# Weight casts moved from GpSimd to ScalarE, with five weight slots in place of six, in an eight-core recurrent and mixture-of-experts layer

## The diff under test

The f32 to bf16 casts of the staged weights leave GpSimd, where they were 8 instructions of 128x512 (4 of 128x1024 for a down matrix), for ScalarE, where each is one `activation` of 128x4096 with Copy. What waits for a cast waits for ScalarE's semaphore. The arena goes from six slots to five, given out in turn (m % 5); a cast waits for the matmuls that read matrix m-5, in place of the matrix six back in the list. The space goes to silu buffers of their own for each of the four column blocks (two before, with a wait for the product in the second half), to four buffers for the squares in the layer norm, and to rows `rA` and `rB` of their own. The last stage's second silu buffer moves from `t1_sb` to `silu_sb`.

```diff
-        warena = sb("warena", [128, 6 * 4096], BF16)
+        warena = sb("warena", [128, 5 * 4096], BF16)
...
-        _mf = m_em[:, :].bitcast(F32)
-        rA = _mf[0:1, 0:TB]
-        rB = _mf[0:1, TB:2 * TB]
+        rA = sb("rA", [1, TB], F32)
+        rB = sb("rB", [1, TB], F32)
...
-        x2 = sb("x2", [128, 2 * TB], BF16)
+        x2 = sb("x2", [128, 4 * TB], BF16)
...
-        silu_sb = sb("silu_sb", [128, 2 * TB], BF16)
+        silu_sb = sb("silu_sb", [128, 4 * TB], BF16)
...
-        def slot_of(m):
-            e, j = divmod(m, 3)
-            return (2 * e + j) % 4 if j < 2 else 4 + (e % 2)
...
-                    slot = slot_of(m)
+                    slot = m % 5
                 nch, wch = (8, 512) if kind == "gu" else (4, 1024)
                 if cast_last[0]:
-                    SY.wait(sgp, cast_last[0])
+                    SY.wait(ssc, cast_last[0])
                 else:
                     SY.wait(sv, PHASE_A_V)
                 SY.op("dma_start",
                       out=xt_buf[:, :].rearrange("p (c t) -> p c t", c=nch),
                       in_=src).inc(sx, 16)
                 n_sx += 1
-                G.wait(sx, 16 * n_sx)
+                SC.wait(sx, 16 * n_sx)
                 if retire_tkt:
-                    G.wait(spe, retire_tkt)
-                for c in range(nch):
-                    kk = G.op("tensor_copy",
-                              warena[:, slot * 4096 + c * wch:
-                                     slot * 4096 + (c + 1) * wch],
-                              xt_buf[:, c * wch:(c + 1) * wch])
-                CAST_T[m] = kk.inc(sgp, 1)
+                    SC.wait(spe, retire_tkt)
+                kk = SC.op("activation",
+                           warena[:, slot * 4096:(slot + 1) * 4096],
+                           xt_buf[:, 0:4096], AF.Copy)
+                CAST_T[m] = kk.inc(ssc, 1)
                 cast_last[0] = CAST_T[m]
...
                         SC.wait(spe, FILLS[ii])
-                        if ih == 1:
-                            SC.wait(sv, T1_PREV)
                         kk = SC.op("activation",
-                                   silu_sb[:, (ic % 2) * TB:(ic % 2 + 1) * TB],
+                                   silu_sb[:, ic * TB:(ic + 1) * TB],
                                    pb[ic % 2][:, :], AF.Silu)
...
                         if 4 <= m < 3 * (E + 1):
-                            wstage(m, RETIRE.get(m - 6))
+                            wstage(m, RETIRE.get(m - 5))
...
-            wstage("D0", RETIRE[3 * (E - 1)], src=dsrc[:, 0:4, :], kind="d", slot=2)
-            wstage("D1", RETIRE[3 * (E - 1) + 1], src=dsrc[:, 4:8, :], kind="d", slot=3)
+            wstage("D0", RETIRE[3 * E - 2], src=dsrc[:, 0:4, :], kind="d", slot=1)
+            wstage("D1", RETIRE[3 * E - 1], src=dsrc[:, 4:8, :], kind="d", slot=2)
...
-            g_bufs = [silu_sb[:, 0:2 * TB], t1_sb[:, 0:2 * TB]]
+            g_bufs = [silu_sb[:, 0:2 * TB], silu_sb[:, 2 * TB:4 * TB]]
```

More of the change, by code:

```diff
@@ L143, in build_nc @@
         x2fv = x2[:, :].bitcast(F32)
-        xbfv = xb[:, :].bitcast(F32)
         r_sb = x2fv[0:E, 0:TB]
-        r2_sb = xbfv[0:E, 0:TB]
+        r2_sb = x2fv[0:E, TB:2 * TB]
         ident = sb("ident", [128, 128], F32)
@@ L183, in dview @@
         def dview(k, oc):
-            o = (2 + k // 4) * 4096 + (k % 4) * 1024 + oc * 128
+            o = (1 + k // 4) * 4096 + (k % 4) * 1024 + oc * 128
             return warena[:, o:o + 128]
@@ L250, in gdma @@
                 src, kind = w_src(m)
-                slot = slot_of(m)
-                sem = sw[m]
+                slot = m % 4
                 if kind == "gu":
@@ L258, in gdma @@
                         "p (c d) -> p c d", c=4)
-                G.op("dma_start", out=dst, in_=src).inc(sem, 16)
+                G.op("dma_start", out=dst, in_=src).inc(sw[slot], 16)
+                slot_uses[slot] += 1
             for m in range(4):
@@ L336, in emit_tile @@
                          xt_c(c, W))
-                    k = V.op("tensor_tensor", x2[:, (c % 2) * TB:(c % 2) * TB + W],
+                    k = V.op("tensor_tensor", x2[:, (c % 4) * TB:(c % 4) * TB + W],
                              xt_c(c, W), xt_c(c, W), ALU.mult).inc(sv, 1)
@@ L349, in emit_tile @@
                     kk = T.op("matmul", pb[5][0:1, 0:W], onesc[:, :],
-                              x2[:, (c % 2) * TB:(c % 2) * TB + W],
+                              x2[:, (c % 4) * TB:(c % 4) * TB + W],
                               start=(c == 0), stop=(c == 7)).inc(spe, 1)
@@ L549, in down_group @@
                     else:
-                        T.wait(sgp, CAST_T[m])
+                        T.wait(ssc, CAST_T[m])
                 for pr in (2 * half, 2 * half + 1):
@@ L558, in down_group @@
                             kk = T.op("matmul", pb[bank][:, :],
-                                      wslot(slot_of(3 * e2 + 2), kk4, oc, "d"),
+                                      wslot((3 * e2 + 2) % 5, kk4, oc, "d"),
                                       ibuf2[:, kk4 * TB:(kk4 + 1) * TB],
@@ L606, in emit_step @@
                             T.op("matmul", pb[bank][:, :],
-                                 wslot(slot_of(3 * e), c, ic, "gu"),
+                                 wslot((3 * e) % 5, c, ic, "gu"),
                                  xnT_c(c, off, TB),
@@ L611, in emit_step @@
                             kk = T.op("matmul", pb[2 + bank][:, :],
-                                      wslot(slot_of(3 * e + 1), c, ic, "gu"),
+                                      wslot((3 * e + 1) % 5, c, ic, "gu"),
                                       xnT_c(c, off, TB),
@@ L636, in emit_step @@
                                   t1_sb[:, ic * TB:(ic + 1) * TB],
-                                  silu_sb[:, (ic % 2) * TB:(ic % 2 + 1) * TB],
+                                  silu_sb[:, ic * TB:(ic + 1) * TB],
                                   pb[2 + ic % 2][:, :], ALU.mult)
                     T1 = kk.inc(sv, 1)
-                    T1_PREV = T1
                     lastv[0] = lastv[1] = lastv[2] = lastv[3] = T1
@@ L697, in emit @@
                     if tb == 0 and pr == 0:
-                        T.wait(sgp, CAST_T["D1"])
+                        T.wait(ssc, CAST_T["D1"])
                     for bank in banks:
```

## What the kernel has to compute

```python
xn = _layernorm(x, axis=-1)                      # x: (2, 8192, 1024) f32
# recurrent part: h = sigmoid(A) * h + xn @ B ;  s = hs @ C + xn @ D
router_logits = sigmoid(xn @ gate_w + gate_b)    # E = 16 experts, top 2, values normalised
def _mlp(x, wg, wu, wd):                         # wg, wu: 1024 x 512, wd: 512 x 1024
    return (silu(x @ wg) * (x @ wu)) @ wd
ffn = xn + _mlp(xn, shared) + sum over the top 2 of value * _mlp(xn, expert)
out = x + s * silu(ffn)
```

## The kernel as it stood

| what | before |
|---|---|
| time, median of 3 runs | 1836.2 us (1832.51 to 1836.68) |
| the profiled execution's own time | 1832.77 us |
| span of its slowest core (core 0) | 1831.2 us |
| TensorE matmul busy | 1583.7 us (86%) |
| VectorE busy | 869.8 us (47%) |
| ScalarE busy | 200.5 us (11%) |
| GpSimd busy | 246.0 us (13%) |
| chain that ended last, share on TensorE | 82% |
| mean granted TensorE clock, core 0 | 0.954 |

### Profiler output for the unedited kernel

The page is one execution under the profiler, slowest core; times in us unless marked ns, Lnnn a source line. Parts: engine busy times, 40 slices in busy tenths (PEclk is TensorE's granted clock), DMA queues, the critical chain, the costliest instruction groups (busy, mean ns, idle before and its releaser), DMA issues.

```text
span 1831.2 us, 18768 instructions; the slowest of 8 cores (1820.2 to 1831.2 us)
## 1 busy us (share of the span) xinstructions
PE 1583.7 (86%) x7074; PEld 683.3 (37%) x7074; DVE 869.8 (47%) x1662; ACT 200.5 (11%) x355; POOL 246.0 (13%) x352
## 2 busy tenths in 40 slices
PE   0133255799999999999999999999999999999996
PEld 0000022344444444444444444444444444444432
DVE  0267743445455444544444554544454544454522
ACT  0000011111111111111111111111111111111111
POOL 1000010011111111010101110111101011110012
PEclk9975577899999999999999999999999999999998
DMA  8921130021323232231212132313223121321079
GB/s 153 154 93 46 46 138 1 1 92 46 93 59 95 78 92 57 82 92 47 92 47 93 47 92 77 99 55 92 71 69 92 47 92 46 92 64 29 1 81 104
DMA packets 58875, 134.80 MB, mean 74 GB/s; under 512 B 3793, under 2 KB 8018, under 8 KB 57762
## 3 DMA queue, kind: packets, MB, share of 16 engines
q1 hardware_dynamic: 48354, 120.66, 23.0%
q0 software_dynamic: 10432, 12.95, 6.0%
HBM read 129.76 MB, written 16.78 MB: 80 GB/s over the span
## 4 chain that ended last, share of the span: by engine, by line
PE 82%; DVE 7%; another core or an unknown queue 4%; DMA 4%; issue 1%; ACT 1%; DVEq 1%; POOLq 0%; ACTq 0%; SPq 0%
PE pb L58 82%; DMA out<-inter_sb 3%; DVE acc L58 2%; DVE x L58 1%; DVEq L70 1%; DVE inter_sb L58 1%; DMA xt_buf<-xt 1%; DVE xnT L58 1%; DVE xb L58 0%; DVE rD L58 0%; DVE m_em L58 0%; ACT m_em L58 0%; ACT L58 0%; DVE mk L58 0%
## 5 line engine op out<-in xcount | busy, mean ns | idle before, releaser
L58 PE MATMUL pb<-xnT,warena 128*128 128x512 bf16 x4608 | 1031.3, 381 | 3.5 <-DVE t_sb L58 3.5
L58 PEld LDWEIGHTS pb<-xnT,warena 128*128 128x128 bf16 x4608 | 445.1, 98 | 552.6 <-issue 37.0
L58 PE MATMUL pb<-inter_sb,warena 128*128 128x512 bf16 x2176 | 491.4, 379 | 0.8 <-DVE acc L58 0.8
L58 DVE TENSOR_TENSOR t_sb<-silu_sb,pb 128x512 bf16<-128x512 bf16 x272 | 187.2, 688 | 635.8 <-ACT silu_sb L58 635.8
L58 DVE TENSOR_TENSOR acc<-acc,pb 128x512 f32<-128x512 f32 x576 | 369.0, 684 | 108.3 <-PE pb L58 107.9
L58 POOL CAST warena<-xt_buf 128x512 bf16<-128x512 f32 (+1 forms) x320 | 218.0, 730 | 1430.0 <-PE pb L58 1011.2
L58 PEld LDWEIGHTS pb<-inter_sb,warena 128*128 128x128 bf16 x2176 | 212.6, 98 | 258.0 <-issue 2.9
L58 ACT ACTIVATE silu_sb<-pb 128x512 bf16<-128x512 f32 x272 | 162.5, 597 | 1240.2 <-PE pb L58 1119.4
L58 DVE TENSOR_TENSOR inter_sb<-t_sb,m_sb 128x512 bf16<-128x512 bf16 x256 | 124.7, 548 | 5.9
L58 PE MATMUL pb<-xb,onesc 128*1 128x512 bf16 (+1 forms) x40 | 21.7, 542 | 95.1 <-DVE x L58 95.1
L58 PE MATMUL pb<-xnT,bsb 128*64 128x512 bf16 (+1 forms) x40 | 16.3, 588 | 56.2 <-DVEq L58 56.2
(11 more groups left out here) (69 smaller groups left out, 232.9 us busy)
## 6 DMA issues: line engine op xcount, KB each, us to landing
xt_buf<-ewu SPq DMA_DIRECT2D x16, 2048.0 KB
xt_buf<-ewd SPq DMA_DIRECT2D x16, 2048.0 KB
xt_buf<-ewg SPq DMA_DIRECT2D x15, 2048.0 KB
out<-xt SPq DMA_DIRECT2D x1, 8192.0 KB
xt_buf<-xt SPq DMA_DIRECT2D x8, 1024.0 KB, 9.7
out<-inter_sb POOLq DMA_DIRECT2D x16, 512.0 KB, 7.6
xt_buf<-dmat SPq DMA_DIRECT2D x2, 2048.0 KB
xt_buf<-xt SPq DMA_DIRECT2D x2, 512.0 KB, 67.7
```

The lines of the kernel that those rows point to most:

```text
L58: return Inst(getattr(self.real, name)(*a, **kw))
```

## A guess before measuring

TensorE was taken to bound the expert steps, without idle time. 1836 us plus 315 (21 for each of 15 experts), 8 (first expert 6, last matrices about 2) and 11 for the clock gave 2170 us, range 2125 to 2235.

## On the chip

The edit cost 13.9% of the run time.

The changed kernel takes 2088.9 us (median, 2084.89 to 2091.36) against 1832.81 us for the kernel before on the same chip (1836.2 us was the median of its first three runs): a ratio of 1.139, with a 95% interval of 1.138 to 1.141. It is 256 us slower. The prediction was 2170 us, with a range of 2125 to 2235.

A forecast was written before the change was run, and what follows sets the result against it.

The forecast's parts named there:

- TensorE bounds the experts' steps: Expert steps: TensorE runs 460 matmuls in 100 us, 217 ns each, with no idle time.
- the cast of 4,096 columns takes 3.5 us: ScalarE's cast of one matrix: 3.5 us, less than eight 512-column silus of 0.60 us (4.8 us).
- TensorE first waits 15 us at each of 15 boundaries: After an expert's last fill: silu, gate cast, up load, up cast take 18.7 us; TensorE's matmuls cover 3.7, so 15 idle.
- each load takes 11 us from issue to cast: Weight loads between experts, one at a time through the one buffer: the up load was put at 11 us.
- a second wait of 6 us follows: New expert's first step: down load and cast 14.5 us, silus and product 2.1; TensorE's 48 matmuls cover 10.4, 6 us idle.
- For the first expert: At the first expert, two of whose matrices are there already, the change costs 6 us.
- the clock costs 11 us beside the waits: After a gap TensorE's lower clock loses about 2 us, mostly hidden in the later wait; 11 us added in all.
- The other side: Queued down matmuls cover loads, product gains from idle GpSimd: 1836 us or slightly below, 1830; within 0.3% 0.01, faster 0.01.

## Looking back

### Why the prediction was right in direction and mechanism and too high in size

**The main cause.** ScalarE executes in order, and the change put three casts behind the last silu of each expert while only one of the three matrices was loaded. So two loads of 8 to 9 us stand inside ScalarE's order, and TensorE waits for the weights. With the casts on the same engine but called one for each step, so that each load has 21 us to land, the kernel took 1828.9 us in place of 2088.9. With the casts back on GpSimd and all other parts of the change kept it took 1831.6 us. With the casts as changed, but the weight loads left out, it took 1924.3 us: waiting for the loads makes 165 us of the cost, and the casts' own time in that place, with the slower clock behind each gap, makes 91. The whole cost of 256 us is the place of the casts in that order; the slots, the buffers and the 177 us of casts as such cost nothing.

**That TensorE bounds the experts' steps and each idle microsecond counts in full:** right. Idle time grew by 220 us and matmul time by 34, and the span by 253.

**That the cast of 4,096 columns takes 3.5 us:** right, 3.62 us.

**That TensorE first waits 15 us at each of 15 boundaries, for silu, gate cast, up load and up cast:** right in its make-up. It waited 12.9 us at the boundary shown, and 198.9 us behind casts in all, 13.2 at each of the 15. Moving the gate cast one step earlier took the first wait down to 0.6 us and the time to 1928.8 us.

**That each load takes 11 us from issue to cast:** this is the step that failed. The prediction took the one load that it looked at, 10.97 us on core 0 of the kernel before, for both loads of a boundary. The changed kernel's up loads took 8.8 to 9.1 us on every core, its down loads 7.9 to 8.3. Already in the kernel before, the same load took different times on different cores. GpSimd's waits for the up loads on core 0 and then on core 2 of the kernel before (us in all, times):

```profile
  DMA xt_buf<-ewu: 163.8, 15
```

```profile
  DMA xt_buf<-ewu: 136.9, 15
```

That is 10.9 us each on core 0 and 9.1 on core 2. Take the cores in pairs, 0 and 1, 2 and 3, and so on. By each core's own times, counted from its first instruction, cores 0 and 1 issued these loads within 0.3 us of each other, and 6 and 7 within 0.2 us; the mean wait of these four was 10.7 us. Cores 2 and 3 were 6.8 us apart, 4 and 5 4.4 us; their mean was 9.2 us. With the casts back on GpSimd, cores 4 and 5 were only 1.7 us apart at the one load of each boundary that GpSimd waited for, and on core 4 it took 10.4 us (9.1 before). In the changed kernel all four pairs are 4 to 8 us apart at the up loads. ScalarE's waits on core 0 of the changed kernel, up and then down loads:

```profile
  DMA xt_buf<-ewu: 132.4, 15
  DMA xt_buf<-ewd: 130.4, 16
```

Inside the changed kernel one load was still slow. At the first expert cores 2 and 3 were 1.2 us apart, and the down load took 7.7 us on core 2 and 10.6 on core 3; at the boundary at 893 us, with core 2's issued 5.5 us ahead, core 3's took 8.0. These are core 3's two down casts:

```profile
383.67 3.62 ACT L58 ACTIVATE warena<-xt_buf 128x4096 bf16<-128x4096 f32 x1 [10.58 <-DMA xt_buf<-ewd]
...
893.04 3.62 ACT L58 ACTIVATE warena<-xt_buf 128x4096 bf16<-128x4096 f32 x1 [7.98 <-DMA xt_buf<-ewd]
```

The Trainium skill bears on this in "HBM Reference", section "Specifications (TRN2)": the two cores of a domain share its bandwidth, about 358 GB/s each, where a core alone reaches about 425. The trace of the changed kernel agrees with the second figure: core 3's down load at 885 to 893 us ran at up to 426 GB/s, once core 2's had landed (at 887 us by that core's own time). That the neighbours' loads collide is read from these offsets; no run set them on purpose. In the sum the two loads were 2 and nearly 3 us too long, 4.8 us for each of 15 boundaries or 72 us, most of the 81 us between 2170 and 2089. The rest of it, by estimate from these rows, is the 11 us for the clock (below) and the 3 us by which the kernel before is faster than the 1836 us of the sum, less 5 us because the casts took 3.62 us in place of 3.5.

**That a second wait of 6 us follows, for the silus behind the down load:** right that there is one, six times too long. It is 1.2 us at the boundary shown and 15 us at the 15 boundaries together. A shorter load takes 3 us from it, and the first 32 matmuls, slowed from 7.07 to 8.93 us, cover 1.9 us more. With the down cast moved one step later the wait vanished and only 29 us came back (2059.7 us); the predicted size would have given 90. For the first expert, two of whose matrices are there already, the prediction had 6 us, which the slowest core met (TensorE waited 0.6 and 5.7 us there), with some luck: its down load took 10.6 us, and on core 0, where it took 8.1, the waits were 0.6 and 3.2 us.

**That the clock costs 11 us beside the waits:** too low. The gate and up matmuls were busy 34 us longer, about 2.1 us for each of the 16 places where TensorE had stood still. That this time lies inside the second wait was right, but then it had to be taken from the 6 us, not added beside them. So the sum puts 11 us on top of a wait that already holds them.

**The other side,** that the time stays at 1836 us if queued down matmuls cover the loads and VectorE's product gains from an idle GpSimd: the down matmuls cover 3.9 us of about 17, as the prediction's own sum had it (3.7), so the condition was not met.

### What to carry to other kernels

Before work is moved to an engine that is idle on average, write down its program order and ask of each moved instruction what it waits for and what stands behind it: a cast that waits for a transfer holds up every instruction after it. The remedy is not to move the work back but to spread it, one piece behind each step, so that its data have landed when its turn comes; here that took 260 us off and left the casts on ScalarE. When a wait is priced from a transfer in the trace, take the transfer's duration from several cores, since one core's may include its neighbour's traffic (10.7 us against 9.2 here).

### What the runs showed of the hardware that was not expected

- A gap of 3 to 4 us on TensorE was mostly, and not always, followed by a lower clock. With the loads left out, TensorE idled 4.1 us, and the granted clock was still 0.99 in the window of the gap, but 0.67 in the 5 us after it; the 31 recorded matmuls took 8.57 us in place of 7.07. All 15 gaps of that length in this run were followed by 0.50 to 0.71. With the gate cast one step earlier the gaps before the second half were shorter: three of 2.8 us were followed by 0.66 to 0.70, and three of 2.9 to 3.0 us by 1.00 and matmuls at full pace. The matmul time of the kernel without loads rose by 32 us in all, half as much again on top of its 62 us of idle time.
- VectorE's product of two bf16 tiles in SBUF became shorter with GpSimd idle. These are its lines on the page of the changed kernel and of the one with the casts back on GpSimd:

```profile
L58 DVE TENSOR_TENSOR inter_sb<-t_sb,m_sb 128x512 bf16<-128x512 bf16 x256 | 91.7, 420 | 5.9
```

```profile
L58 DVE TENSOR_TENSOR inter_sb<-t_sb,m_sb 128x512 bf16<-128x512 bf16 x256 | 115.9, 514 | 5.9
```

  The mean is 420 ns in place of 514 (548 in the kernel before). The Trainium skill, "SBUF — State Buffer", section "SBUF: two separate sides", tells of a port pair that VectorE and GpSimd share and that one instruction holds alone, also for a VectorE operation with two inputs in SBUF against a GpSimd operation that reads SBUF; the rows agree in direction. VectorE was not what TensorE waited for, so this moved the time little or not at all.
